# Halving a gate product over two steps of a recurrence

## The edit

In passes 3 to 15 the gate product of a chunk is made in two instructions: the half of tile p in the odd slot of the even step, and that of tile p-3 in the odd slot of the next step. The down matmul of each half follows its own product, and the up product of chunk e+2 follows the second. The silu of a chunk stands one step ahead of its gate, in an odd step, where it stood two ahead in most passes. The two copies of a batch of four transposed states move one step earlier, from odd to even steps. The sums of a pass are taken after step 40 in place of 39. The new functions are in the diff whole.

```diff
--- before.py
+++ after.py
@@ -52,8 +52,7 @@
 def silu_at(p, e):
     if p == 0 or p == LAST_TILE_PASS:
         return gate_at(p, e) - 2
-    fast = p == 1 or p == TILES + 1 or (p == TILES and e >= BEFORE_TURN)
-    return gate_at(p, e) - (1 if fast else 2)
+    return gate_at(p, e) - 1
 
 
 def first_up_at(p, e):
@@ -68,6 +67,11 @@
 def deep(p):
 
     return 4 if p in (0, LAST_TILE_PASS) else 2
+
+
+def in_halves(p):
+
+    return 3 <= p < TILES
 
 
 def shared_at(p):
@@ -119,7 +123,7 @@
 
 def copies_at(b):
 
-    return 2 * (BATCH * b + BATCH + 3), 2 * (BATCH * b + BATCH + 5)
+    return 2 * (BATCH * b + BATCH + 2), 2 * (BATCH * b + BATCH + 4)
 
 
 def ask_at(b):
@@ -129,7 +133,7 @@
 
 TAKES = ((81, 83, 85, 87), (15, 17, 19, 21))
 CELL_SILU, CELL_PRODUCT, CELL_MATMUL, CELL_SUM = (91, 25), (95, 27), 28, 29
-SUMS_AFTER = 39
+SUMS_AFTER = 40
 INPUTS_DVE = (83, 87, 91, 103, 107, 111)
 INPUTS_PE = (92, 94, 98, 102)
 INPUTS_ACT = (93, 97, 101, 107, 111, 115, 119)
@@ -237,6 +241,7 @@
         gd, gp, gt, ga = sem("gd"), sem("gp"), sem("gt"), sem("ga")
         shared_up_done, shared_silu_done = sem("shared_up_done"), sem("shared_silu_done")
         up_done, silu_done, gated, down_done = sem("up_done"), sem("silu_done"), sem("gated"), sem("down_done")
+        first_half_gated = sem("first_half_gated")
         sums_done, twice_built = sem("sums_done"), sem("twice_built")
         out_stored = [sem("out_stored0"), sem("out_stored1")]
         pd, pp, pt, pa = sem("pd"), sem("pp"), sem("pt"), sem("pa")
@@ -428,9 +433,12 @@
                     pe.wait_ge(weights_in, 16 * 8)
                 pe.matmul(shared_ps[:, cols], WSU[:], XT[p % 2][:, both, :], start=True, stop=True).then_inc(shared_up_done, 1)
 
-            def down(p, e):
-                pe.wait_ge(gated, p * EC + e + 1)
-                if e == 0:
+            def down(p, e, only=None):
+                if only == 0:
+                    pe.wait_ge(first_half_gated, (p - 3) * EC + e + 1)
+                else:
+                    pe.wait_ge(gated, p * EC + e + 1)
+                if e == 0 and only != 1:
                     if p > 0:
                         pe.wait_ge(sums_done, p)
                     else:
@@ -439,8 +447,10 @@
                     pe.matmul(acc_ps[:, cols], TWICE[:], XX[p % 2][:, both, :], start=True, stop=False)
                 us = ffns(p)
                 for u in us:
-                    ins = pe.matmul(acc[u], HG[:, e % BUFS, u, :], WD[:, e, :], start=False, stop=(e == EC - 1 and u == us[-1]))
-                ins.then_inc(down_done, 1)
+                    if only is None or only == u:
+                        ins = pe.matmul(acc[u], HG[:, e % BUFS, u, :], WD[:, e, :], start=False, stop=(e == EC - 1 and u == us[-1]))
+                if only != 0:
+                    ins.then_inc(down_done, 1)
 
             def shared_down(p):
                 pe.wait_ge(shared_silu_done, p + 1)
@@ -504,7 +514,14 @@
                 for p in (k, k + 1):
                     if ffns(p):
                         for e in range(EC):
-                            if 2 * gate_at(p, e) + 1 == 2 * STEPS * k + slot:
+                            if in_halves(p):
+                                if 2 * gate_at(p, e) + 1 == 2 * STEPS * k + slot:
+                                    down(p, e, 0)
+                                if 2 * gate_at(p, e) + 3 == 2 * STEPS * k + slot:
+                                    if e + 2 < EC:
+                                        up(p, e + 2)
+                                    down(p, e, 1)
+                            elif 2 * gate_at(p, e) + 1 == 2 * STEPS * k + slot:
                                 if deep(p) == 2 and e + 2 < EC:
                                     up(p, e + 2)
                                 down(p, e)
@@ -842,6 +859,11 @@
                     if slot == at:
                         route_merged(p, n)
 
+            def gate_half(p, e, u):
+                dve.wait_ge(silu_done, p * EC + e + 1)
+                dve.tensor_tensor(HG[:, e % BUFS, u, :], HS[:, e % BUFS, u, :], up_ps[e % deep(p)][:, 256 + P * u:256 + P * u + P],
+                                  ALU.mult).then_inc(gated if u else first_half_gated, 1)
+
             def gate(p, e):
                 us, both, cols = us_of(p)
                 dve.wait_ge(silu_done, p * EC + e + 1)
@@ -916,7 +938,11 @@
                 for p in (k, k + 1):
                     if ffns(p):
                         for e in range(EC):
-                            if 2 * gate_at(p, e) + 1 == 2 * STEPS * k + slot:
+                            if in_halves(p):
+                                for u in range(2):
+                                    if 2 * gate_at(p, e) + 1 + 2 * u == 2 * STEPS * k + slot:
+                                        gate_half(p, e, u)
+                            elif 2 * gate_at(p, e) + 1 == 2 * STEPS * k + slot:
                                 gate(p, e)
                 if there(k - 2) and slot == CELL_PRODUCT[1]:
                     cell_product(k - 2, 1)
```

## The computation

```python
# expert layer, on layernorm(x): 64 experts, 8 chosen for a row
shared = silu(xf @ Ws_up) @ Ws_down
aff = xf @ centroids.T;  idx = top_k(aff + bias, 8);  w = sigmoid(aff[idx]);  w /= sum(w)
h = silu(einsum('td,edf->etf', xf, W_up));  y = einsum('etf,efd->etd', h, W_down)
ffn = shared + einsum('etd,te->td', y, cw)            # cw: w at the chosen experts, else 0

# recurrence, on layernorm(x), over t, for each batch and head
kn = k / (norm(k) + 1e-6)
S = tanh(beta * S + (v - S @ kn)[:, None] * kn[None, :])
out = (S @ q) * silu(S @ q)

x = x + 0.5 * ffn(ln(x));  x = x + cell(ln(x)) @ W_out.T;  x = x + 0.5 * ffn(ln(x))
```

## The kernel as it stood

| | |
|---|---|
| measured, median of 3 | 1588.7 us |
| profiled execution, own time | 1589.91 us |
| its span | 1588.1 us |
| busy: PE, DVE, ACT, POOL | 83%, 93%, 88%, 6% |
| chain that ended last: DVE, PE, ACT, issue | 74%, 11%, 8%, 7% |
| granted TensorE clock, mean | 0.956 |
| gate product on DVE, 128x256, between 300 and 1400 us | 379, mean 414 ns |
| silu of the chunk on ACT, there | 379, mean 369 ns |
| copy of two transposes on ACT, there | 378, mean 356 ns |

### One profiled run, no edit

One profiled execution on the slowest core, in us unless ns is written; L12 is line 12 of the kernel. 1 busy time (PEld: TensorE's weight loads), 2 busy tenths in 40 slices (PEclk: granted clock), 3 DMA queues, 4 the chain that ended last, 5 costly groups with the idle time before them and its releaser, 6 DMA issues.

```text
span 1588.1 us, 40634 instructions
## 1 busy us (share of the span) xinstructions
PE 1312.6 (83%) x8252; PEld 1136.3 (72%) x8252; DVE 1477.1 (93%) x14359; ACT 1402.4 (88%) x5827; POOL 92.2 (6%) x176
## 2 busy tenths in 40 slices
PE   6678888888888888888888888888888888878877
PEld 6577777777767777776776777777677777667776
DVE  4699999999999999999999999999999999999983
ACT  3599899999999999999999999999999999999882
POOL 1100000000000000000000000000000000000000
PEclk9697699999999999999999999999999999998798
DMA  6504114050410405041040504104050410405000
GB/s 134 115 4 94 22 29 89 5 114 5 94 22 25 94 5 114 4 92 23 22 97 5 114 4 91 26 15 104 5 114 2 90 29 10 107 4 114 4 4 2
DMA packets 43499, 81.27 MB, mean 51 GB/s; under 512 B 23856, under 2 KB 32880, under 8 KB 37104
## 3 DMA queue, kind: packets, MB, share of 16 engines
q1 hardware_dynamic: 43248, 78.67, 22.5%
HBM read 75.43 MB, written 3.21 MB: 50 GB/s over the span
## 4 chain that ended last, share of the span: by engine, by line
DVE 74%; PE 11%; ACT 8%; issue 7%; POOL 0%; DVEq 0%; POOLq 0%; ACTq 0%
DVE PR L886 25%; DVE UU L905 17%; DVE WT L899 10%; DVE HG L848 8%; DVE QS L894 7%; ACT QS L657 3%; DVE DEL L886 3%; PE up L421 2%; PE acc_ps L442 2%; PE asked_ps L493 2%; ACT SR L664 2%; PE up L422 2%; ACT SQ L589 1%; PE turned_ps L481 1%; ACT HS L565 1%
## 5 line engine op out<-in xcount | busy, mean ns | idle before, releaser
L886 DVE CUSTOM_DVE_ANT_0 PR<-SR,KB 128x33 f32<-128x33 f32 x4096 | 621.9, 189 | 13.4 <-ACT SR L664 7.3
L664 ACT ACTIVATE SR<-UU 128x64 f32<-128x64 f32 x2048 | 523.7, 256 | 67.2 <-DVE UU L905 19.1
L657 ACT ACTIVATE QS<-SR,BN 128x32 f32<-128x32 f32 x2048 | 551.1, 318 | 23.6
L421 PE MATMUL up<-XT,WU 128*128 128x256 f32 (+1 forms) x1152 | 370.0, 405 | 189.8 <-DVE HG L848 186.4
L905 DVE TENSOR_TENSOR UU<-QS,WT 128x64 f32<-128x64 f32 x2048 | 451.4, 220 | 28.8 <-ACT QS L657 15.4
L899 DVE TENSOR_TENSOR WT<-KB,DEL 128x64 f32<-128x64 f32 x2048 | 448.2, 219 | 0.4 <-issue 0.2
L421 PEld LDWEIGHTS up<-XT,WU 128*128 128x128 f32 x1152 | 183.2, 200 | 268.4 <-DVE HG L848 261.6
L442 PE MATMUL acc_ps<-WD,HG 128*128 128x128 f32 x2048 | 338.8, 281 | 10.8 <-DVE HG L848 10.7
L442 PEld LDWEIGHTS acc_ps<-WD,HG 128*128 128x128 f32 x2048 | 315.6, 196 | 39.0 <-DVE HG L848 18.3
L886 DVE DVE_READ_ACCUMULATOR2_ANT DEL<- 128x1 f32 x4096 | 339.5, 83 | 0.9 <-issue 0.4
L422 PE MATMUL up<-CT,SEL 128*128 128x256 f32 (+1 forms) x1152 | 320.2, 361 | 0.0
(11 more groups left out here) (99 smaller groups left out, 662.8 us busy)
## 6 DMA issues: line engine op xcount, KB each, us to landing
KB<-key_rows SPq DMA_DIRECT2D x192, 264.0 KB, 9.7
KB<-key_rows SPq DMA_DIRECT2D x64, 198.0 KB, 3.7
KB<-key_rows SPq DMA_DIRECT2D x64, 66.0 KB, 2.1
key_rows<-KT SPq DMA_DIRECT2D x32, 66.0 KB, 2.2
WU<-in_w_up SPq DMA_DIRECT2D x4, 512.0 KB, 6.8
WD<-in_w_down SPq DMA_DIRECT2D x4, 512.0 KB, 7.5
XX<-in_x SPq DMA_DIRECT2D x32, 32.0 KB, 2.1
out_y<-X1OUT SPq DMA_DIRECT2D x32, 32.0 KB, 1.9
```

What stands on the lines that cost most here:

```text
L421: pe.matmul(to[:, cols], WU[:, e, :, :], XT[p % 2][:, both, :], start=True, stop=True)
L657: ins = act.activation(QS[:, 1, :, hh], half_of(SR, (t - 1) % RING, 1).rearrange("p (j g) -> p g j", g=2)[:, hh, :], ACT.Identity, scale=B ...
L664: act.activation(half_of(SR, t % RING, h), UU[:, h, :, :].rearrange("p j g -> p (j g)"), ACT.Tanh).then_inc(s_done, 1)
L886: ins = dve.tensor_tensor_reduce(PR[:, g, :], rows_of(SR, (t - 1) % RING, h)[:, hh, :], rows_of(KB, t, h)[:, hh, :], 1.0, 0.0, ALU.mult, A ...
```

## Forecast, written ahead of the run

VectorE was taken to set the pace; splitting adds about 1.0 us a tile, 13 us in 13 passes, about half hidden, so 7 us more: 1595 us, 8 times in 10 between 1577 and 1609 us.

## Measured

Slower: a run takes 1.3% more time than it did.

The changed kernel takes 1609.4 us, median of four runs (1605.6 to 1611.0), against 1588.8 us for the kernel before, run beside it: ratio 1.0127, 95% interval 1.0108 to 1.0146. It is slower, by about 20 us where 6 were forecast, and the median lies 0.4 us above the stated range (the ratio on the 1588.7 us of before gives 1608.9 us, just inside it).

The account below looks back on a forecast made before the run.

Parts of the forecast that it names:

- VectorE sets the pace: Where the change acts, VectorE bounds the time: 74% of the chain that ended last, with the recurrence through VectorE and ScalarE.
- a half product uses the 0.11 us: In odd steps without other work, half products fill VectorE's open 0.11 us; a pair goes from 0.72 to 0.68 us.
- pairs with other work of VectorE in their odd step pay for the splitting: Side work sits in 21 of a tile's 32 odd steps and fills the gap; such a pair takes 0.07 us more.
- this adds up to 1.0 us a tile, half of it hidden, about 7 us in all: VectorE's sum: 21 x 0.07 - 11 x 0.04 us a tile, 13 us in 13 passes, half taken as hidden.
- a place that hides a cost: Where ScalarE ends last, as where UU waited 0.20 us for QS, a later product was to cost nothing.
- the strongest way to the other side: Shorter even steps and moved copies free the recurrence of ScalarE stalls: about 1575 us; chance of faster by over 0.2%: 0.32.
- TensorE's two-part down products and the later up product cost nothing: On TensorE, down products in two parts and up products a step later were given nothing, since the gates showed no wait.
- silu and copies only change places: On ScalarE, silu and the copies move to other steps while their work stays the same.

## Review

### Why the prediction was right in its direction and wrong in its size

The kernel went from 1588.8 to 1609.4 us, ratio 1.0127 (1.0108 to 1.0146). The main cause is TensorE's order of work in the handoff between two passes of the expert layer, steps 38 to 47 of each tile, and the half clock that came with TensorE's waits there. A half product that ends a step later moves the up product behind it from an even to an odd step of TensorE, and TensorE takes its work in order. There the up products came to stand so that other work waited with them, or they with it. These ten steps grew from 14.52 to 16.41 us a tile; the other 54 together shrank by 0.24 us. In the four of twelve tiles in which TensorE's clock stayed at 2.4 GHz they took 15.5 us, in the eight in which it fell to 1.2 GHz for 3.4 us they took 16.9 us: about half of the 1.9 us a tile is the order alone, and about half goes with the half clock. With the first two up products of a pass put one step later and its first four chunks gated whole, 28 of 32 chunks still in halves, the kernel took 1585.3 us, 0.4% less than the kernel before (ratio 0.9960, 0.9945 to 0.9975), and no low clock was left in those tiles.

- **That VectorE sets the pace, and that a half product uses the 0.11 us which VectorE leaves open between WT and UU in an odd step without other work: right.** WT, half gate and UU follow in 0.33 us in both steps, where they took 0.47 and 0.25. A pair of steps without side work went from 2.73 to 2.66 us; I had said 0.04 us less and it is 0.07. It sets the pace less often in the changed kernel: in the chain that ended last its share fell from 74% to 64%, and that of TensorE and ScalarE rose from 19% to 28%.
- **That pairs with other work of VectorE in their odd step pay for the splitting: right.** I had said 0.07 us more; steps 28 and 29 went from 3.00 to 3.06, and the 17 such pairs outside the handoff are 0.05 us longer on average, from 0.08 less to 0.19 more. The half product held VectorE for 0.20 us, the whole one for 0.33. The Trainium skill's page "VectorE: DVE Perf Modes", section on the TRN2 errata, says that a VectorE instruction on SBUF data pays a fixed cost besides its elements; this trace shows the same for these, which read one operand from PSUM: twice 0.20 against 0.33.
- **That this adds up to 1.0 us a tile, half of it hidden, about 7 us in all: wrong, too high.** Outside the handoff a tile is 0.24 us shorter. With halves for 26 of 32 chunks and the handoff left in the old order the kernel took 1589.3 us against 1592.0 (ratio 0.9981, 0.9971 to 0.9990), so the splitting costs no time on balance. Three terms of the sum were off, each the same way: the pairs with side work cost 0.05 us in place of 0.07, those without gained 0.07 in place of 0.04, and the pair of step 8 became 0.41 us shorter. There UU had waited 0.20 us for ScalarE's QS behind a whole gate; I had counted such a wait as a place that hides a cost, and the half gate did away with it (step 8 from 1.78 to 1.33 us on average, and unchanged where only silu and copies were moved). I had also named such stalls as the strongest way to the other side, and this one was real, but not one in each of the 416 pairs.
- **That TensorE's two-part down products and the later up product cost nothing, as the gates showed no wait: wrong, and this step failed.** The gates of the kernel before indeed wait for nothing between 300 and 1400 us. But the up product waits for the gate, and TensorE, which takes its work in order, holds everything behind it meanwhile. Three effects followed. The first up products of the next pass kept their place and waited 0.93 and 0.99 us for gates that now end a step later, with transposes and query products behind them: putting the two one step later alone brought 1609.4 to 1599.4 us (ratio to before 1.0127 to 1.0058), with step 39 from 1.74 to 1.33 and step 41 from 2.00 to 1.52. The up product that had filled the wait at the query products of step 43 came to stand behind it: the waits there grew from 0.87 to 2.08 us in one tile and from 10.5 to 19.6 us over twelve. And TensorE was then late for the transpose of the normalised input in step 46: step 47 took 1.53 us where the clock stayed up and 2.77 to 3.14 us in the five tiles where it fell behind that wait, against 1.38. Gating the first four chunks whole as well took another 14 us away, from 1599.4 to 1585.3 (ratio 1.0058 to 0.9960); most of that goes with the half clock, since with the up products moved alone the steps 38 to 47 took 14.8 us in the tiles with full clock and 16.2 us in the others, and 14.7 us with both edits.
- **That silu and copies only change places: right.** With these moves alone and all gates whole the kernel took 1590.3 us against 1590.3. With halves but the copies back in odd steps it took 1676.3 us, since TensorE then waited 139.9 us for the copies between 300 and 1400 us, with the up products behind it; the earlier copies are a condition for the halves.
- **The forecast** of 1595 us, between 1577 and 1609, had the right sign by luck, for a reason that the runs refute: the expected cost on VectorE was not there, and the one that came was given nothing.

The shares of order and clock come from comparing tiles of one execution; no run changed the clock alone. Open is also why the clock fell in some tiles and not in others with the same waits, and how much of step 47's delay at full clock is the longer wait and how much the extra work in front of the transpose: both were undone together.

### What to carry to other kernels

When a change makes a result come a step later, list everything on other engines that waits for it and everything that stands behind those in their queues; "the consumer has slack" says nothing of the work queued behind the consumer. Look above all at the seams, the first and last chunks of a pipelined pass, since their placement is often written apart from the steady pattern: here one line of such code was worth 10 us and the steady state next to nothing. A table of step lengths by position, before beside after, shows whether a cost is spread or sits at one place.

### What was unexpected of the hardware

- TensorE's clock fell to 1.2 GHz for 3.4 us in 8 of 12 handoffs of the changed kernel, although TensorE waited there for at most 2.08 us in one piece, and although it was busy in all 3.40 us of the stretch that was looked at. In five it began 1.3 to 1.5 us after the end of a wait of 1.8 to 2.1 us, in three 2.2 to 2.3 us after the second of two waits of 0.93 and 0.99 us that lay 3 us apart. Four handoffs with all these waits kept full clock, and so did one with a wait of 2.14 us in the kernel with the two up products moved. In the same tiles of the kernel before, where the wait at the query products is 0.9 us at most, the clock never fell. So such waits make the low clock possible and not certain, and the times of a kernel that has them spread: with the last two chunks whole 1602.7 us at a mean granted clock of 0.952 and 1615.4 us at 0.938. With the two up products moved and the first four chunks whole, four runs lie between 1585.1 and 1585.7 us.
- A half gate of 128 elements and a statistics instruction of the same length both hold VectorE for 0.20 us from start to start, although their durations are 278 and 287 ns on average.
